# One order per engine instead of one common order, and one row of five PSUM banks, in a three-part decoder layer

### What does this kernel compute?

```python
def attn(x):      # L0_attn, per sequence
    Q, K, V = proj(wq, bq), proj(wk, bk), proj(wv, bv)
    Q, K = rope(Q), rope(K)
    scores = einsum('bhqd,bhkd->bhqk', Q, K) / scale + pos_diff * log_decay
    out = softmax(scores) @ V
    on = (out - mean) / sqrt(var + 1e-5) * gamma + beta   # over tokens and channels of a head
    return (silu(x @ wg.T + bg) * on) @ wo.T + bo
def xattn(q_in, ctx):   # L0_xattn
    q, k, v = q_in @ Wq.T + bq, ctx @ Wk.T + bk, ctx @ Wv.T + bv
    return softmax(q @ k.T * scale) @ v @ Wo.T + bo
def ffn(x):       # L0_ffn
    h = relu(einsum('btd,ndh->nbth', x, W_enc) + b_enc)
    recon = einsum('nbth,nhd->nbtd', h, W_dec) + b_dec
    adp = connected_idx[argmin(mean((recon - x) ** 2), axis=0)]
    return x @ W_base + b_base + relu(x @ W_down[adp] + b_down[adp]) @ W_up[adp] + b_up[adp]
x = x + attn(layernorm(x)); x = x + xattn(layernorm(x), ctx_1024); x = x + ffn(layernorm(x))
```

### What was edited?

Each engine gets its own list for the start, the repeated period and the end. The lists of before and after hold the same tasks, but a task's place on one engine no longer follows its place on another. The order of projections and scores on TensorE decides the banks: `W`, each half of `S`, and the projection tasks now take the next bank of one rotation of five (0 to 4, the last three added after `Q6` and `Q7`), and wait for that bank's last reader. Two waits on ScalarE are on the products that read a buffer instead of on later work: the rounding of the context (`c`), and the rounding of the probabilities (`strans`). In the start, SyncE's list loads parts of x, the context and the constant rows ahead of the first weight (`gl0`). The lists of the start and the end are shown in part, and the loops over `STEPS` in the other engines change in the same way as that of TensorE.

```diff
-ORDER = """
-    sbias0 M0 sbias1 sscore0 sscore1 M1 smean smax0 sbias2 k0 sdev M2 c0 k1 svar c1 sexp0 sbias3 M3 sscore2 X0
-    snew k2 smax1 k3 smax2 M4 sexp1 W0 k4 strans0 M5 sgate sexp2 sscore3 c2 S0 tnorm0 k5 S1 smax3 M6 k6 sturn O0
-    S2 M7 O1 X1 strans1 sout0 S3 M8 W1 c3 sexp3 O2 sout1 tnorm1 strans2 S4 M9 O3 sproj S5 c4 M10 k7 strans3 O4
-    S6 M11 c5 O5 sln sout2 X2 S7 snt v0 M12 W2 kst0 nturn O6 S8 sout3 O7 M13 S9 nproj M14 O8 S10 v1 M15 O9 X3
-    sbv S11 v2 O10 W3 ttrans O11 S12 c6 v3 S13 ssum v4 O12 S14 c7 v5 O13 S15 kst1 tproj O14 O15
-""".split()
...
-FIRST = """
-    gx0.0 gs0.0 gx1.0 gl0.0 gv0.0 gn0.0 gl1.0 gn1.0 gs1.0 dec0.0 gv1.0 gw0.0 gc0.0 gl2.0 gt0.0 gl3.0 gt1.0 gx2.0
-    gx3.0 gn2.0 gw1.0 gn3.0 gt2.0 gw2.0 gt3.0 gw3.0 c0.0 Q0.0 gs2.0 gs3.0 Q1.0 gv2.0 gl4.0 R0.0 gn4.0 gl5.0 gl6.0
-    gw4.0 c1.0 gv3.0 gn5.0 c2.0 gl7.0 gt4.0 gw5.0 gt5.0 H0.0 Q2.0 gn6.0 V0.0 Hs0.0 gl8.0 R1.0 gw6.0 gt6.0 c3.0 gw7.0
...
-LAST = """
-    smean.7 M0.6 sdev.7 M1.6 svar.7 M2.6 snew.7 xl.0 k0.7 M3.6 X0.6 v0.7 M4.6 W0.6 sgate.7 k1.7 M5.6 S0.6 sturn.7
-    S1.6 M6.6 k2.7 O0.6 xl.1 M7.6 tnorm0.5 X1.6 S2.6 sproj.7 M8.6 O1.6 S3.6 xl.2 sln.7 W1.6 k3.7 M9.6 O2.6 S4.6 O3.6
...
+ORDER = {
+    "PE": """
+        M0 sscore0 smean sscore1 sscore2 M1 k0 sscore3 M2 v0 M3 k1 M4 W0 k2 svar S0 k3 M5 strans0 k4 O0 S1 M6 k5 M7 k6 M8
+        S2 strans1 M9 W1 sturn O1 sout0 strans2 M10 S3 sproj S4 O2 M11 O3 S5 k7 M12 sout1 W2 O4 strans3 M13 S6 O5 nturn S7
+        v1 M14 O6 S8 S9 O7 M15 nproj O8 S10 v2 W3 S11 O9 v3 sout2 S12 sout3 O10 O11 S13 v4 S14 ttrans O12 v5 S15 O13 tproj
+        O14 O15
+    """.split(),
+    "ACT": """
+        c0 sdev c1 k0 sexp0 sexp1 v0 k1 W0 c2 c3 k2 svar S0 sexp2 k3 c4 strans0 c5 k4 S1 k5 k6 S2 strans1 sturn W1 strans2
+        S3 sexp3 S4 sln S5 k7 W2 strans3 S6 S7 nturn v1 S8 S9 nproj S10 v2 c6 S11 W3 v3 S12 S13 v4 S14 ttrans c7 S15 v5
+    """.split(),
+    "DVE": """
+        M0 smean sscore0 M1 sscore1 smax0 smax1 M2 tnorm0 sscore2 M3 k0 X0 sscore3 sdev v0 k1 smax2 svar M4 k2 smax3 snew
+        M5 k3 strans0 M6 sgate k4 M7 k5 X1 M8 k6 M9 strans1 sturn strans2 M10 sout0 sproj M11 snt X2 O3 M12 k7 sout1
+        strans3 M13 nturn M14 v1 O7 M15 tnorm1 nproj X3 v2 sout2 v3 sout3 O11 v4 ssum ttrans v5 tproj O15
+    """.split(),
+    "POOL": """
+        sbias0 sbias1 c0 c1 sbias2 sbias3 c2 c3 S0 snew c4 S1 S2 c5 S3 S4 S5 S6 S7 S8 S9 tnorm1 S10 S11 c6 S12 sbv S13 S14
+        c7 S15 snt
+    """.split(),
+    "SP": """
+        c0 c1 sscore3 smean c2 c3 c4 kst0 c5 nproj sgate c6 c7 kst1 tproj sout3
+    """.split(),
+}
+FIRST = {
+    "PE": """
+        gn0.0 gn1.0 gn2.0 gn3.0 gn4.0 gn5.0 Q0.0 Q1.0 gn6.0 Q2.0 gn7.0 V0.0 Q3.0 dp0.0 G0.0 Q4.0 G1.0 Q5.0 k0.0 V1.0 k1.0
+        dp1.0 G2.0 sscore0.0 sscore1.0 Q6.0 G3.0 sscore2.0 strans0.0 sscore3.0 Q7.0 strans1.0 V2.0 strans2.0 sout0.0 V3.0
...
+    "SP": """
+        gx0.0 gc0.0 gx1.0 smean.0 gx2.0 gr0.0 gl0.0 c0.0 gl1.0 gl2.0 gx3.0 c1.0 gl3.0 gl4.0 gl5.0 c2.0 c3.0 gl6.0 gl7.0
+        c4.0 gl8.0 c5.0 gl9.0 Hs0.0 Hs1.0 c6.0 c7.0 Hs2.0 Vo0.0 gl10.0 gl11.0 c0.1 gl12.0 Hs3.0 Go0.0 go0.0 c1.1 Hs4.0
+        Go1.0 Hs5.0 Go2.0 Vo1.0 sscore3.0 gl13.0 gg0.0 Vo2.0 Go3.0 Hs6.0 gl14.0 c2.1 Vo3.0 Vo4.0 Go4.0 c3.1 sout3.0 Hs7.0
...
+LAST = {
...
+        O11.6 S13.6 M1.7 v4.7 M2.7 S14.6 O12.6 S15.6 O13.6 M3.7 ttrans.5 v5.7 M4.7 W0.7 O14.6 S0.7 M5.7 S1.7 O15.6 S2.7
+        ft.0 ft.1 M6.7 O0.7 M7.7 O1.7 ft.2 ft.3 M8.7 O2.7 tproj.5 W1.7 S3.7 M9.7 e0.0 S4.7 M10.7 e1.0 S5.7 O3.7 M11.7 d0.0
+        d1.0 M12.7 d2.0 O4.7 d3.0 S6.7 e2.0 d4.0 d5.0 S7.7 W2.7 M13.7 O5.7 d6.0 M14.7 d7.0 O6.7 S8.7 M15.7 O7.7 S9.7 e3.0
+        d8.0 O8.7 S10.7 d9.0 W3.7 d10.0 d11.0 O9.7 S11.7 e4.0 d12.0 O10.7 d13.0 d14.0 S12.7 d15.0 ttrans.6 e5.0 d16.0
+        O11.7 d17.0 S13.7 tproj.6 S14.7 d18.0 O12.7 O13.7 S15.7 e6.0 d19.0 O14.7 d20.0 d21.0 O15.7 d22.0 ft.4 e7.0 d23.0
+        ttrans.7 ft.5 d24.0 d25.0 tproj.7 d26.0 ft.6 d27.0 d28.0 d29.0 ft.7 d30.0 e0.1 d31.0 e1.1 d0.1 d1.1 d2.1 d3.1 e2.1
+        tot.0 e3.1 d4.1 d5.1 d6.1 d7.1 d8.1 d9.1 e4.1 d10.1 d11.1 d12.1 e5.1 d13.1 d14.1 d15.1 d16.1 d17.1 e6.1 d18.1
+        d19.1 d20.1 d21.1 base.0 d22.1 d23.1 e7.1 d24.1 d25.1 d26.1 dn.0 d27.1 d28.1 d29.1 d30.1 d31.1 base.1 up.0 dn.1
+        dn.2 tot.1 base.2 base.3 up.1 dn.3 base.4 base.5 up.2 up.3 base.6 dn.4 dn.5 base.7 up.4 dn.6 up.5 dn.7 up.6 up.7
+    """.split(),
...
-STEPS = steps_of(FIRST, ORDER, LAST)
+STEPS = {e: steps_of(FIRST[e], ORDER[e], LAST[e]) for e in ("PE", "ACT", "DVE", "POOL", "SP")}
+PRODUCTS = STEPS["PE"]
...
-MORE_BANKS = {("M", H - 1, B - 1): (5, 6), ("S", H - 1, B - 1): (2, 3, 4), ("O", H - 1, B - 1): (7,)}
+
+MORE_BANKS = {("Q", 6, 0): (2, 3), ("Q", 7, 0): (4,), ("M", H - 1, B - 1): (5, 6), ("O", H - 1, B - 1): (7,)}
+USES = {"S": 2}
 
 
 def banks():
 
 
     bank, before, order, had, kept = {}, {}, list(PJ_FIRST), {}, {}
-    for step in STEPS:
+    for step in PRODUCTS:
         task, arg, n = step
-        if step in PJ_AT:
-            k = next(x for x in order if x not in kept.values())
-            order.remove(k)
-            order.append(k)
-            bank[step], before[step] = k, had.get(k)
-            if task == "base":
-                kept[n] = k
-            else:
-                had[k] = step
+        if task in PJ_TASKS + ("W", "S"):
+            for use in range(USES.get(task, 1)):
+                k = next(x for x in order if x not in kept.values())
+                order.remove(k)
+                order.append(k)
+                bank[(*step, use)], before[(*step, use)] = k, had.get(k)
+                if task == "base":
+                    kept[n] = k
+                else:
+                    had[k] = (*step, use)
         elif task == "up":
             k = kept.pop(n)
-            bank[step], had[k] = k, step
+            bank[(*step, 0)], had[k] = k, (*step, 0)
         if step in MORE_BANKS:
-            order = list(MORE_BANKS[step]) + order
-            had.update((k, step) for k in MORE_BANKS[step])
+            new = list(MORE_BANKS[step])
+            order = order + new if task == "Q" else new + order
+            had.update((k, (*step, 0)) for k in new)
     return bank, before
 
 
                     if arg == 0:
-                        after(act, s_vlo, NVU * (n - 1))
-                        after(act, s_klo, NKU * (n - 1))
+
+                        after(act, pj_ready, context_read(n - 2))
                     act.wait_ge(s_cst[hf], 16 * (C * n + c + 1))
                     act.activation(ch[:, n % 2, 0, c, hf * SH:(hf + 1) * SH], cst[:, hf], ACT.Copy).then_inc(s_chi, 1)
                 elif task == "k":
                     act.activation(qst[96:97, n % 2, GROUP * arg:GROUP * (arg + 1), 0:T],
-                                   ps[96:97, ST + u % 3, 0:GROUP * T].rearrange("p (h t) -> p h t", t=T),
-                                   ACT.Copy).then_inc(st_free, 1)
+                                   ps[96:97, bank_of(task, arg, n), 0:GROUP * T].rearrange("p (h t) -> p h t", t=T),
+                                   ACT.Copy).then_inc(w_free, 1)
                 elif task == "S":
                     for t in range(2):
                         u = ST_AT[task, arg, n] + t
-                        src = ps[:, ST + u % 3, 0:KT // 2 * T].rearrange("p (k t) -> p k t", t=T)
+                        src = ps[:, bank_of(task, arg, n, t), 0:KT // 2 * T].rearrange("p (k t) -> p k t", t=T)
                         act.wait_ge(st_ready, u + 1)
                         after(act, s_pl, 2 * H * n + 2 * arg + t - 2)
                         act.activation(p32[:, (2 * H * n + 2 * arg + t) % 3], src, ACT.Exp, scale=SC).then_inc(s_p32, 1)
...
                     ins.then_inc(s_sexp, 1)
                 elif task == "strans":
                     act.wait_ge(pj_ready, ready_of(task, arg, n))
-                    after(act, s_sout, NG * n + arg - 1)
+
+                    after(act, pj_ready, ready_of("sout", (arg + 2) % NG, n if arg >= 2 else n - 1))
                     act.activation(sph[:, arg % 2, :, 0:T],
                                    ps[0:T, bank_of(task, arg, n), 0:GROUP * T].rearrange("p (h t) -> p h t", t=T),
                                    ACT.Copy).then_inc(s_shi, 1)
 
-            for task, arg, n in STEPS:
-                bank = PJ_BANK.get((task, arg, n))
-                if PJ_BEFORE.get((task, arg, n)) is not None:
-                    s, value = last_read(*PJ_BEFORE[task, arg, n])
+            def bank_free(task, arg, n, use=0):
+
+                if PJ_BEFORE.get((task, arg, n, use)) is not None:
+                    s, value = last_read(*PJ_BEFORE[task, arg, n, use])
                     pe.wait_ge(s, value)
+                return PJ_BANK.get((task, arg, n, use))
+
+            for task, arg, n in STEPS["PE"]:
+                bank = bank_free(task, arg, n)
                 if task in ("gn", "V", "G"):
                     bank, at = TURN_BANK[task, arg], TURNS.index((task, arg))
                     if at >= 2:
...
```

(65 more changed lines are left out.)

55 lines of the change are left out of this document (44 added, 11 removed).

### What did one profiled run look like?

How to read it: one execution, slowest core, us unless ns; L and a number is a source line. 1 busy time by engine, 2 the same in 40 slices (tenths; PEclk the granted TensorE clock), 3 DMA queues, 4 the chain that set the end, 5 groups by cost and what they waited for, 6 DMA issues and landing times.

```text
span 751.3 us, 17713 instructions
## 1 busy us (share of the span) xinstructions
PE 675.8 (90%) x6421; PEld 419.6 (56%) x6421; DVE 542.2 (72%) x1033; ACT 488.9 (65%) x1236; POOL 433.7 (58%) x488
## 2 busy tenths in 40 slices
...
GB/s 177 207 171 163 199 190 170 136 112 52 102 110 92 75 83 90 90 91 111 66 100 100 85 86 79 99 48 61 126 15 133 141 58 30 29 29 29 30 25 120
DMA packets 82987, 73.43 MB, mean 98 GB/s; under 512 B 46101, under 2 KB 71957, under 8 KB 82902
## 3 DMA queue, kind: packets, MB, share of 16 engines
...
## 4 chain that ended last, share of the span: by engine, by line
PE 70%; DVE 14%; ACT 5%; issue 4%; POOL 4%; DMA 2%; ACTq 1%; SPq 0%; DVEq 0%; POOLq 0%
PE b_ps L67 53%; PE b_ps L1380 4%; PE b_ps L1398 4%; PE b_ps L1410 3%; DVE b_mx L1061 2%; POOL b_late L641 2%; DVE b_keys L1048 2%; ACT b_keys L786 2%; PE b_ps L1412 1%; DMA pd<-in_pos_diff 1%; DVE b_late L967 1%; PE b_ps L1435 1%; PE b_ps L1458 1%; PE b_ps L1429 1%; PE b_ps L1388 1%
## 5 line engine op out<-in xcount | busy, mean ns | idle before, releaser
L641 POOL TENSOR_TENSOR b_late<-b_late 128x300 f16<-128x300 f32 x256 | 196.1, 789 | 97.7 <-ACT b_late L815 97.7
L67 PE MATMUL b_ps<-k_xWkv,k_ch 128*128 128x512 f16 (+1 forms) x576 | 131.9, 379 | 0.0
L67 PE MATMUL b_ps<-k_ch,k_xWkv 128*128 128x361 f16 x768 | 128.9, 319 | 1.4 <-DVE b_keys L1048 0.9
L1061 DVE TENSOR_REDUCE b_mx<-b_ps 100x1 f32<-100x722 f32 x128 | 115.0, 899 | 6.4 <-PE b_ps L1380 6.1
L812 ACT ACTIVATE b_late<-b_ps 128x300 f32<-128x300 f32 x256 | 110.4, 431 | 10.0 <-PE b_ps L1398 9.4
L636 POOL TENSOR_TENSOR k_ch<-b_cst,k_ch 128x361 f16<-128x361 f32 x64 | 58.8, 920 | 94.8 <-ACT k_ch L778 94.7
L815 ACT ACTIVATE b_late<-b_ps 128x300 f16<-128x300 f32 x256 | 112.8, 441 | 0.0
...
L786 ACT ACTIVATE b_keys<-b_ps,cols 128x361 f16<-128x361 f32 x64 | 36.0, 563 | 73.8 <-PE b_ps L67 72.7
...
L1380 PE MATMUL b_ps<-b_late 96*128 96x361 f16 x256 | 62.2, 324 | 11.8 <-DVE b_mx L1061 11.8
L1398 PE MATMUL b_ps<-b_late 128*128 128x100 f16 x768 | 56.4, 209 | 2.6 <-ACT b_late L803 1.5
L1048 DVE SCALAR_TENSOR_TENSOR b_keys<-b_ps,cols,b_keys 128x361 f16<-128x361 f32 x64 | 38.0, 593 | 26.7 <-ACT b_keys L786 25.3
...
## 6 DMA issues: line engine op xcount, KB each, us to landing
...
b_late<-b_q SPq DMA_DIRECT2D x96, 25.0 KB, 1.9
...
```

The lines of the kernel that those rows point to most:

```text
L67: mm = pe.matmul(out, stationary(a, c), moving(b, c), start=(start and i == 0), stop=(stop and i == len(steps) - 1))
L641: pool.tensor_tensor(pl[:, arg % 2, half, 0:T], p32[:, (2 * H * n + 2 * arg + t) % 3], ph[:, arg % 2, half, 0:T], ALU.subtract).then_inc(s ...
L1061: dve.tensor_reduce(mx[:, arg:arg + 1], ps[0:T, MX:MX + 2, 0:SH], AX.XY, ALU.max).then_inc(mx_done, 1)
```

### What were the times without the change?

| | before |
|---|---|
| time, median of 3 runs (us) | 751.42 (750.3 to 751.62) |
| the profiled execution's own time (us) | 753.12 |
| its span in the trace (us) | 751.3 |
| PE busy (us, share of the span) | 675.8 (90%) |
| DVE busy | 542.2 (72%) |
| ACT busy | 488.9 (65%) |
| POOL busy | 433.7 (58%) |
| chain that ended last, by engine | PE 70%, DVE 14%, ACT 5%, issue 4%, POOL 4%, DMA 2% |

### What was expected?

The prediction took TensorE to bound the kernel and summed 4 us (bank readers), 3 us (maxima) and 7 us (tail) to 14 us, 751.4 - 14 = about 737 us, 8 in 10 between 720 and 755 us.

### Did it help?

The edit saved 1.6% of the run time.

The changed kernel takes 739.96 us (median of 4 runs, 738.55 to 742.78), the kernel before, run with it, 750.86 us (4 runs): ratio 0.9843, 95% interval 0.9815 to 0.9871. By the ratio that is about 12 us less; the medians differ by 10.9 us. The profiled execution took 739.0 us, its span is 737.2 us.

A forecast was written before the change was run, and what follows sets the result against it.

The forecast's parts named there:

- The opening gives nothing: Start of the kernel: left at zero gain, since the first large product starts late either way.
- the prediction's way to a slower kernel: Banks tie scores to projections, and first weights queue behind 2 MB of loads (about 10 us); together 758 us, slower 0.21.
- The periods give 7 us: Repeated periods, 113 to 570 us: about 4 us from waits on bank readers, 3 us from the maxima's wait.
- a better place for the products `M`: Repeated periods: separate engine queues can place M better against the maxima's wait of 10.5 us; counted 3 us.
- The bank readers give 4 us: Repeated periods: one row of five banks takes back about 4 us of the 3.7 and 1.1 us waits on readers.
- The tail gives 7 us: Tail: totals placed behind further products, expert products using the scores' banks sooner; counted 7 us.
- No more than the idle time can be won: Repeated periods: TensorE is busy 433.6 of 457 us, so no order wins more than the idle 23.4 us.

### Why was the prediction right, and for the wrong reasons?

The forecast was 737 us, the kernel takes 739.96 us. The size came out by luck, because two errors cancel: the start, counted at nothing, gives 11.7 us, and the periods, counted as a gain of 7 us, lose some 8 (9.7 by their new list, less 2 by the new banks and earlier waits).

- **"The opening gives nothing."** This step failed. The opening makes the gain: with the start list alone put back on all engines the kernel takes 751.43 us, 0.9999 of the kernel before, against 0.9843 with it. The prediction looked at how late the first large product starts and stopped there. That product does start later, at 29.0 instead of 23.3 us, with rows, x and context loaded ahead of the weights, as the prediction's way to a slower kernel said (it counted up to 10 us for it). But the same loads are what stood in the way later: in the kernel before they were issued at 86 us, a store of values queued behind them, ScalarE stood still 6.80 us waiting for it, VectorE 5.1 us behind ScalarE, and TensorE was busy only 11.84 of the 17 us after 91 us. After the change TensorE is busy without a gap from 29 to 108 us. **The main cause of the measured gain is the new order of the start, worth 11.7 us, and about half of that is the moved loads**: moving only these four loads from 86 to 47 us, in the kernel before, gives 747.62 us, ratio 0.9923, 5.8 us less. The other half lies elsewhere in the start and was not taken apart.
- **"The periods give 7 us" (4 from bank readers, 3 from a better place for the products `M`, whose maxima VectorE reduces).** This failed in its sign. The bank waits did go, but the new period list costs more than they gave: with the old period list and all else as changed the kernel takes 731.24 us, 9.7 us less. The waits on the maxima grew instead of falling, 10.5 to 15.9 us. Most of the loss is a transfer: SyncE's new list puts six loads for the next self-attention ahead of two context loads, ScalarE stands on the context, VectorE's residue and its maxima wait behind it. With the context loads issued first, nothing else moved, the wait falls from 11.1 to 5.0 us between 235 and 520 us and the kernel takes 732.79 us, 6.8 us less. Even then the waits on the maxima from 113 to 570 us are 9.8 us, against 10.5 in the kernel before, so the new place of `M` gave under 1 us of the 3. The rest of the loss, some 3 us, was not traced; `W`'s new wait of 6.1 us is a candidate.
- **"The bank readers give 4 us."** Half. With all old lists, the new banks and the two earlier waits on ScalarE the kernel takes 750.59 us, ratio 0.9974, 2 us less. The waits on the maxima over the whole span were 13.8 us in that kernel, against 11.8 us in the kernel before, which suggests that part of what the readers gave turned into the next wait in line.
- **"The tail gives 7 us"** (the outputs' waits on GpSimd's residues, the loss totals' waits, expert products that start sooner). The number held: with the end list alone put back the kernel takes 748.13 us, ratio 0.9941, so the new end list is worth 7.4 us. The path held in part. The waits named did fall, outputs from 7.4 to 3.1 us and loss totals from 4.0 and 2.0 to 2.2 us, but the expert products' wait on GpSimd's residue grew from 0.7 to 4.9 us. At equal work (the columns moved by the matmuls from 435 us to 510 of 616, and from there to the end; columns of the rows as before: stretch, length, busy time of each engine from TensorE on, granted clock, DMA), first before, then after:

```profile
518.50:615.20 96.70, 86.41 (x841) 54.32 (x839) 66.89 (x124) 63.31 (x165) 48.77 (x58) 0.93 0.34 93
615.20:751.30 136.10, 116.77 (x868) 65.08 (x865) 95.97 (x183) 88.93 (x197) 86.47 (x93) 0.95 0.14 41
```

```profile
512.30:599.90 87.60, 82.34 (x895) 53.61 (x894) 67.32 (x132) 62.46 (x165) 50.12 (x58) 0.98 0.34 89
599.90:737.20 137.30, 115.80 (x867) 64.59 (x863) 99.72 (x181) 87.54 (x199) 92.91 (x95) 0.97 0.17 51
```

The two stretches together are 7.9 us shorter, but TensorE's idle time in them falls by only 2.9 us; 5.0 us is TensorE's busy time for the same work, at a higher granted clock, which the prediction did not count. And the last stretch, with the loss totals and the expert products, gains nothing.

- **"No more than the idle time can be won."** It was said of the periods, where nothing was won, so it was not put to the test; but its measure moves: over the whole kernel TensorE's busy time itself fell, by 12.1 of the span's 14.1 us, with the same 6421 products, and its idle time by 2.0. Part of that is the clock, below.

The sum by what the runs show: start about -11.7 us (0.9999 to 0.9843), end -7.4 us, periods +9.7 us, banks and earlier waits -2 us, together -11.4 us, against -11.8 us measured. The first three are each a difference of two ratios, uncertain by 0.3 to 0.4% (2 to 3 us), and they need not add up exactly.

The store issued behind the row loads is one place where the Trainium skill bears: the page "DMA: Bandwidth & Descriptors", section "Queues, rings and completion order", says that each DMA engine consumes the descriptors of a ring in order. The trace fits it: the store, issued 1.9 us after the first of 800 KB of rows, landed 8.0 us after its issue, where the median of such stores is 5.5 us. It does not tell the order in the ring from a shared bandwidth.
